# The last steps of a Mamba and feed-forward layer and the first steps of the attention behind it, issued in turns on every engine

## The chip, the cores and the metric

The kernel runs on one core of one Trainium2 chip. The metric is the device time of one execution in microseconds (us); lower is better. Its engines are named as in the profile: PE (matrix products), DVE (vector), ACT (activations), POOL (GpSimd) and SP (it issues the DMAs here).

## What is computed

16 sequences of 512 tokens, width 128, pass through two layers. `_layernorm` has no weights.

```python
x = x + _layernorm(_L0_attn_ref(_layernorm(x)))   # Mamba block: conv, selective scan, gate, out
x = x + _layernorm(_L0_ffn_ref(_layernorm(x)))    # silu(x w1) * (x w2), gelu(. h1), gelu(. h2), w3
x = x + _layernorm(_L1_attn_ref(_layernorm(x)))   # differential attention, 16 score heads of 8
x = x + _layernorm(_L1_ffn_ref(_layernorm(x)))    # 32 experts, 4 chosen, and a shared one
```

## The kernel before, in words

The residual of all 16 sequences stays on the chip (`residual`). Three stages follow one another: `layer0` (Mamba block and feed-forward network), `layer1_attention`, `layer1_experts`. Each is a block of its own with one written program for each engine; between two blocks every engine waits for all others. An engine takes its instructions strictly in the order written.

**layer0.** A loop runs over the sequences in pairs. One step is `NP` = 32 scan positions, or `NT` = 64 half positions `at`. While sequence s is scanned (`drive`, `scan` on DVE, `decay` on ACT, `weigh` on POOL, `gather_y` on PE), the hand-written tables put other work of neighbouring sequences at fixed `at`: `prepare(s + 1)`, `mix_end(s - 1)` (the end of the Mamba block), `feed(s - 1)` and `feed_end(s - 2)` (the feed-forward network, spread over two steps). So after the loop a tail is left: one pass of 64 half positions with `mix_end` of sequence 15, `feed_end` of sequence 14 and `feed` of sequence 15, and one with `feed_end` of sequence 15. The feed-forward network is a serial chain through one PSUM tile `p_ffn`: PE writes a piece, ACT (`f_read`) or DVE (`f_gate`) reads it, and only then does PE write the next. In the order of `feed`: `f_turn` (25), `f_first` pieces 0 to 3 (28, 30, 32, 34), a silu over all four, `f_second` pieces (39, 42, 45, 48) with `f_gate` behind each, `f_hidden1` pieces (51 to 61), a gelu; in `feed_end`: `f_hidden2` pieces (4 to 14), a gelu, `f_third` in two parts (18, 19), then `f_out`, statistics and `f_add` on POOL.

**layer1_attention.** Ahead of its loop it sets constants and prepares two sequences. For a sequence, `prepare2` normalizes (`x_stat`, `x_normalize` on DVE, `rstd` on POOL), turns (`x_turn` on PE) and projects queries and keys (`project_qk`, `qk_copy`), and they are split into three bf16 parts: `part1` and `part2` on ACT, `rest1` and `part3` on POOL. SP saves the parts to HBM (`save`) and loads them back stacked by head (`load`, groups of heads `g`). With that, 64 score tiles are computed in 16 blocks `n` of up to five (`score` on PE, `row_max` on DVE, three PSUM tiles between them), only for their maxima, which are turned (`turn_max`), split (`split_max`) and stacked by DMA (`stack_max`). Ahead of the loop this is done for sequence 0; in the loop for s + 1, beside the transposed scores of s (`score_T`, into `p_scores_T`).

**layer1_experts** is not touched, but its weights `w2` are: `layer1_attention` begins with their load (3.4 MB).

In the table of `feed`, as an example, on PE:

```python
            if at == 25:
                f_turn(s)
            if at in (28, 30, 32, 34):
                f_first(s, (at - 28) // 2)
```

Of the kernel before, what the change touches and what calls it, by code (L numbers as in the profile page):

```python
# [7 lines left out]
F32 = mybir.dt.float32  # L8
# [50 lines left out]

def columns(parts):  # L60
# [23 lines left out]
def layer0(nc, ctx, sems, passed, x_in, w0_in, s0_in, dt_scratch, c_scratch, xr, out, NB):  # L84
# [5 lines left out]
    def sb(name, shape, dtype=F32):  # L90
        return ctx.enter_context(nc.sbuf_tensor(name, shape, dtype))

    def pb(name, shape):
        return ctx.enter_context(nc.psum_tensor(name, shape, F32))
# [29 lines left out]
    dA = sb("decay", [P, RA, T])  # L124
    hs = sb("state", [P, RH, T])
# [11 lines left out]
    a_neg = sb("a_neg", [P, NT])  # L137
    w_taps = sb("w_taps", [P, TAPS, DI])
    w_z = sb("w_z", [P, DI])
    pick_b = sb("pick_b0", [P, NG0, P], BF16)  # L140
# [11 lines left out]
    rnT = sb("rms_normed_T", [P, TAPS - 1 + T])  # L152
    u = sb("u", [P, 2, NH, T])
    z = sb("z", [P, 2, NH, T])
    bsp = sb("b_parts", [P, 2, T], BF16)
    dd = sb("dt_dtu", [P, 2, NH, T])
    dt_rep = sb("dt_rep", [P, 2, 2, T])
    du_rep = sb("dtu_rep", [P, 2, 2, T])
    crep = sb("c_rep", [P, NG0, T])
# [13 lines left out]
    p_dr = pb("p_drive", [P, 2, T])  # L173
    p_b = [pb(f"p_b{k}", [P, T]) for k in range(2)]
# [10 lines left out]
    setup_pe = sem("setup_pe")  # L185
    SETUP_FIRST, SETUP_VEC = 5, 13
# [95 lines left out]
    block = ctx.enter_context(nc.Block())  # L282

    @block.sync
    def _(sp):
# [111 lines left out]
    @block.tensor  # L397
    def _(pe):
# [201 lines left out]
        with pe.Fori(0, NB // 2) as m:  # L600
            for b in range(2):
                s = 2 * m + b
                for j in range(NP):
# [3 lines left out]
                    for at in (2 * j, 2 * j + 1):  # L607
# [11 lines left out]
    @block.scalar  # L619
    def _(act):  # L620
# [201 lines left out]
    @block.vector  # L822
    def _(dve):
# [142 lines left out]
        with dve.Fori(0, NB // 2) as m:  # L966
            for b in range(2):
                s = 2 * m + b
                for j in range(NP):
                    drive(s, b, j)  # L970
                    scan(s, j)
                    for at in (2 * j, 2 * j + 1):
# [5 lines left out]
                        feed(s - 1, at)  # L978
        for at in range(NT):
            mix_end(NB - 1, 1, at)  # L980
            feed_end(NB - 2, at)
            feed(NB - 1, at)
        for at in range(NT):
            feed_end(NB - 1, at)

    @block.gpsimd
    def _(pool):
# [152 lines left out]
        with pool.Fori(0, NB // 2) as m:  # L1140
            for b in range(2):
                s = 2 * m + b
                for j in range(NP):
                    weigh(s, b, j)
                    for at in (2 * j, 2 * j + 1):
# [5 lines left out]
                        feed(s - 1, at)  # L1151
# [1422 lines left out]
```

## Time and profile before

| | |
|---|---|
| median of 3 runs | 4172.75 us (4157.46 to 4176.79) |
| the profiled execution | 4171.08 us, span 4169.3 us |
| mean granted clock of PE, 1 = 2.4 GHz | 0.904 |
| busy shares of the span | PE 87%, DVE 80%, POOL 58%, ACT 57% |

The shares are of the whole span; the change touches one place near its middle, from the end of layer0's loop (about 2137 us from the span's start) to the first transposed score of the attention's loop (2343.2 us). How that stretch runs has to be read from the trace there.

### The profile page before, as it was taken

The page shows a single profiled execution, that of the slowest core. Times are in us where ns is not written, and L with a number is a line of the kernel's source. Part 1 is how long each engine was busy: PE and PEld are TensorE (multiplying, and loading weights), DVE is VectorE, ACT ScalarE, POOL GpSimd, SP SyncE. Part 2 cuts the span into 40 slices and gives each one's busy share as a digit, 9 for nine tenths or more (in the row PEclk, how much of TensorE's full clock was granted, in tenths as well). Part 3 has the DMA queues.
Part 4 walks back from the last instruction along what each step waited for, and adds up shares of the span by engine and source line. Part 5 has one row for each costly group of instructions (what it writes and reads, how often), then busy time and mean ns, then how long its engine had stood idle before and what let it go on. Part 6 is the DMA issues. An engine that isn't in the chain of part 4 may idle for free. (4 is left out here: it accounts for less than half of the span.)

```text
span 4169.3 us, 52633 instructions
## 1 busy us (share of the span) xinstructions
PE 3619.8 (87%) x12456; PEld 1279.6 (31%) x12456; DVE 3346.0 (80%) x5035; ACT 2370.6 (57%) x3622; POOL 2397.8 (58%) x1611
## 2 busy tenths in 40 slices
PE   6888888888888888888874889999999969999998
PEld 2222222222222222222221233333333324444444
DVE  6999999999999999999951888878888856566655
ACT  4767667676667766677641366666666633333332
POOL 3888888888888888888851122212222224444444
PEclk8898998989889899898987799989999879999999
DMA  4111211112111021110111111111111122322231
GB/s 148 62 57 36 71 62 61 57 35 71 62 66 57 31 71 62 66 61 31 66 51 57 60 45 62 40 54 53 40 62 54 40 72 86 121 96 87 88 122 57
DMA packets 146903, 268.68 MB, mean 64 GB/s; under 512 B 16574, under 2 KB 40014, under 8 KB 146286
## 3 DMA queue, kind: packets, MB, share of 16 engines
q1 hardware_dynamic: 146670, 266.62, 19.3%
q14 instruction: 214, 1.75, 0.1%
q8 instruction: 19, 0.31, 0.0%
HBM read 226.23 MB, written 38.34 MB: 63 GB/s over the span
## 5 line engine op out<-in xcount | busy, mean ns | idle before, releaser
L1067 POOL TENSOR_TENSOR state<-state,c_rep 128x1024 f32<-128x1024 f32 x512 | 1202.0, 2362 | 304.3 <-DVE state L915 289.6
L915 DVE TENSOR_TENSOR_SCAN state<-decay,p_drive 128x1024 f32<-128x1024 f32 x512 | 1170.7, 2286 | 60.0 <-DVE p_drive L907 17.7
L1751 DVE TENSOR_REDUCE row_max<-p_scores 128x1 f32<-128x512 f32 x1088 | 685.4, 680 | 158.7 <-PE p_scores L1497 156.7
L1645 ACT ACTIVATE probs_T<-p_scores_T 128x512 f32<-128x512 f32 x1024 | 563.8, 597 | 341.7 <-PE p_scores_T L1515 336.8
L726 ACT ACTIVATE decay<-dt_rep,a_neg 128x511 f32<-128x511 f32 x1030 | 672.1, 711 | 80.5 <-DVE state L915 78.7
L907 DVE TENSOR_TENSOR p_drive<-dtu_rep,p_b 128x1024 f32<-128x1024 f32 x512 | 627.3, 1225 | 61.5 <-issue 17.3
L472 PE MATMUL p_y<-state,w 128*32 128x512 f32 x2064 | 611.9, 675 | 44.3 <-DVE u L886 44.2
L2498 POOL TENSOR_TENSOR gated<-gated,route_rep 128x512 f32<-128x512 f32 x256 | 325.2, 1276 | 304.0 <-ACT gated L2240 297.6
L1497 PE MATMUL p_scores<-k_stack,q_stack 72*128 72x512 bf16 x1088 | 453.0, 429 | 32.3 <-DMA q_stack<-q_k_scratch 19.4
L1515 PE MATMUL p_scores_T<-q_stack,k_stack 75*128 75x512 bf16 x1024 | 412.9, 413 | 56.2 <-DMA q_stack<-minus_max_parts 44.3
L745 ACT ACTIVATE ffn_raw<-p_ffn,w 128x512 f32<-128x512 f32 x208 | 142.5, 685 | 528.8 <-PE p_ffn L532 257.4
L2421 DVE TENSOR_TENSOR hidden<-p_up,gated 128x512 f32<-128x512 f32 x272 | 184.5, 684 | 282.0 <-POOL gated L2498 279.5
L461 PE MATMUL p_b<-b_parts,pick_b 128*128 128x512 bf16 x514 | 210.7, 410 | 199.9 <-DVE p_drive L907 199.6
L2240 ACT ACTIVATE gated<-p_gate 128x512 f32<-128x512 f32 x272 | 162.0, 598 | 353.2 <-PE p_gate L2166 353.0
L1527 PE MATMUL p_out<-probs_T,v_and_one 128*32 128x512 f32 x2048 | 293.6, 647 | 10.7 <-ACT out_T L1650 6.7
L522 PE MATMUL p_ffn<-ffn_gated,w 128*128 128x512 f32 x544 | 275.8, 642 | 27.9 <-DVE ffn_gated L929 25.6
L532 PE MATMUL p_ffn<-ffn_gated,w 128*128 128x512 f32 x576 | 288.9, 637 | 7.3 <-ACT ffn_gated L750 4.2
L2176 PE MATMUL p_down<-hidden,w 128*128 128x512 f32 x550 | 282.4, 595 | 4.5 <-DVE hidden L2421 4.5
L2166 PE MATMUL p_gate<-exp_in_T,w 128*128 128x512 f32 x544 | 280.1, 597 | 0.0
L2169 PE MATMUL p_up<-exp_in_T,w 128*128 128x512 f32 x544 | 278.7, 594 | 0.0
L1888 POOL TENSOR_SCALAR l_rstd<-l_mean_var 128x4 f32<-128x4 f32 x35 | 8.0, 228 | 448.0 <-DVE l_mean_var L1728 448.0
L1515 PEld LDWEIGHTS p_scores_T<-q_stack,k_stack 75*128 75x128 bf16 x1024 | 100.9, 101 | 411.5 <-ACT probs_T L1645 244.3
(230 smaller groups left out, 4583.9 us busy)
## 6 DMA issues: line engine op xcount, KB each, us to landing
route_rep<-route_scratch SPq DMA_DIRECT2D x256, 256.0 KB, 4.7
c_rep<-c_scratch SPq DMA_DIRECT2D x136, 256.0 KB, 3.0
dt_rep<-dt_scratch SPq DMA_DIRECT2D x130, 256.0 KB, 3.1
dtu_rep<-dt_scratch SPq DMA_DIRECT2D x130, 256.0 KB, 3.0
k_stack<-q_k_scratch SPq DMA_DIRECT2D x216, 96.0 KB
q_stack<-q_k_scratch SPq DMA_DIRECT2D x216, 96.0 KB
dt_scratch<-dt_dtu SPq DMA_DIRECT2D x34, 512.0 KB, 3.9
q_k_scratch<-q_k_parts SPq DMA_DIRECT2D x36, 384.0 KB, 2.8
```

What stands on the lines that cost most here:

```text
L472: last = nc.tensor.matmul(p_y[at:at + DL, :], W("gather"), hs[:, (2 * j + k) % RH, :], start=(g == 0), stop=(g == NG0 - 1))
L532: mm = nc.tensor.matmul(p_f[:, :], W("h2", FK, FH)[:, k, m * P:(m + 1) * P], fg[:, k, :], start=(k == 0), stop=(k == FK - 1))
L726: nc.scalar.activation(dA[:, i % RA, 1:], dt_rep[:, k % 2, i % 2, 1:], ACT.Exp, scale=a_neg[:, i:i + 1]).then_inc(decayed.sem, 1)
L907: nc.vector.tensor_tensor(p_dr[:, :, :], du_rep[:, k % 2, :, :], p_b[j % 2][:, :].unsqueeze(1).broadcast_to([P, 2, T]), ALU.mult)\
L915: nc.vector.tensor_tensor_scan(flat(pair(hs, j)), flat(pair(dA, j)), flat(p_dr[:, :, :]), 0.0, ALU.mult, ALU.add).then_inc(scanned.sem, 1)
L1067: nc.gpsimd.tensor_tensor(pair(hs, j), pair(hs, j), crep[:, j % NG0, :].unsqueeze(1).broadcast_to([P, 2, T]), ALU.mult)\
L1497: nc.tensor.matmul(p_s[i % 3][:, :], qs[0:KR, b, h, j * P:(j + 1) * P], ks[0:KR, b, h, :], start=True, stop=True).then_inc(s_ready.sem, 1)
L1515: nc.tensor.matmul(p_st[i % 2][:, :], ks[:, b, h, j * P:(j + 1) * P], qs[:, b, h, :], start=True, stop=True).then_inc(st_ready.sem, 1)
L1527: last = nc.tensor.matmul(p_o[32 * a:32 * a + 32, :], va[:, b, j, g * GH // 2 + a // 2, :], pt[:, (GH * n + a) % RP, :], start=(j == 0), s ...
L1645: nc.scalar.activation(pt[:, i % RP, :], p_st[i % 2][:, :], ACT.Exp).then_inc(exped.sem, 1)
L1751: nc.vector.tensor_reduce(mx[:, j, h:h + 1], p_s[i % 3][:, :], AX.X, ALU.max).then_inc(maxed.sem, 1)
L2498: nc.gpsimd.tensor_tensor(sg[:, k, :], sg[:, k, :], w_rep[:, b % 2, n, :], ALU.mult)\
```

## The change

`layer0` and `layer1_attention` no longer open blocks of their own. Each returns, per engine, a generator: a program that gives control back at its `yield`s. One block runs the two generators of an engine in turns. layer0's yields once at the end of its loop, and then after each of the 128 half positions of its tail. The attention's yields after each of the 32 preparation steps ahead of its loop (turn k below: turns 0 to 15 are `prepare2(0, 0, n)`, turns 16 to 31 are block n = k - 16 of the scores of sequence 0 with `prepare2(1, 1, n)`). `ATT_STEPS[k]` says after how many half positions of the tail turn k is issued.

Tiles that only layer0's loop uses (`decay`, `state`, `p_drive`, `p_b` and others) are allocated from the other side of SBUF and PSUM, and the attention's preparation tiles (`k_stack`, `q_stack`, `p_scores`, `p_misc` and others) lie where they were. SP therefore waits for the last reader of each and sets `loop_over`; every engine's attention program waits for it. Tiles of the attention's loop (`probs_T`, `p_scores_T`, `p_out` and others) lie where layer0's tail still works, so all engines wait for the last residual sum of layer0 (`layer0_over`) ahead of the attention's loop; `w2` is loaded after that. In the attention's preparation, DVE and POOL also take single operations at other turns, and the setting of constants is split in a part ahead of it (`SET_EARLY`) and one behind (`set_for_loop`).

```diff
+ATT_STEPS = [9, 9, 11, 14, 15, 16, 17, 18, 19, 20, 21, 22, 23, 24, 25, 26] + \
+            [28 + 5 * n for n in range(13)] + [92, 96, 100]
+def in_turns(first, second):
+    next(first)
+    done = 0
+    for at in ATT_STEPS:
+        while done < at:
+            next(first, None)
+            done += 1
+        next(second, None)
+    for _ in first:
+        pass
+    for _ in second:
+        pass
...
-    block = ctx.enter_context(nc.Block())
-    @block.sync
-    def _(sp):
+    def sync_program(sp):
...
+        sp.wait_ge(decayed.sem, decayed.at(NB, 2 * LEADP))
+        sp.wait_ge(uz_read.sem, uz_read.at(NB))
+        sp.wait_ge(scanned.sem, scanned.at(NB - 1))
+        sp.wait_ge(b_spread.sem, b_spread.at(NB, 2))
+        sp.wait_ge(du_done.sem, du_done.at(NB))
+        sp.wait_ge(b_split.sem, b_split.at(NB))
+        sp.wait_ge(weighed.sem, weighed.at(NB - 1))
+        sp.wait_ge(gathered.sem, gathered.at(NB - 1))
+        sp.sem_inc(loop_over, 1)
+        yield
...
+        yield
         for at in range(NT):
             mix_end(NB - 1, 1, at, last_step=True)
             feed_end(NB - 2, at)
             feed(NB - 1, at)
+            yield
         for at in range(NT):
             feed_end(NB - 1, at)
+            yield
...
-        sp.dma_start(w2[:, :], w2_in).then_inc(w2_loaded, 16)
...
         stack_max(0, 0)
+        layer0_over(sp)
+        sp.dma_start(w2[:, :], w2_in).then_inc(w2_loaded, 16)
...
         for n in range(BLOCKS):
             prepare2(0, 0, n)
+            yield
         for n in range(BLOCKS):
             prepare2(1, 1, n)
             for i in score_tiles(n):
                 score(0, 0, i)
             prepare1(0, 0, n)
+            yield
+        layer0_over(pe)
+        pe.wait_ge(set_vec, SET_VEC)
+        nc.tensor.matmul(p_o[:, :], ident, pt[:, 0, :], start=True, stop=True).then_inc(set_pe, 1)
...
+        for n in range(BLOCKS):
+            if n == 2:
+                rstd(0, 0, x_stats, x_rstd)
+            if n == 7:
+                rest1(0)
+            if n == 9:
+                part3(0)
+            if n == 12:
+                rstd(1, 0, x_stats, x_rstd)
+            yield
```

The first of two places at which the prediction works: PE, from the third part of the last feed-forward network but one to the first product of the last one. Before (L544 is `f_third`, L496 `f_turn`, L505 `f_first`):

```order
L544 MATMUL p_ffn<-w,ffn_gated 128x128 [waits g2_gelu]
L544 MATMUL p_ffn<-w,ffn_gated 128x128 x15
L496 MATMUL p_ffn<-w,rms_normed 128x128 [waits f3_read,f_norm]
L496 MATMUL p_ffn<-w,rms_normed 128x128 x3
L505 MATMUL p_ffn<-ffn_in_T,w 128x512 [waits f_copied]
L505 MATMUL p_ffn<-ffn_in_T,w 128x512 [waits f1_read] x3
```

In the changed program (L564 `f_third`, L516 `f_turn`, L1537 `score`, L525 `f_first`):

```order
L516 MATMUL p_ffn<-w,rms_normed 128x128 [waits f3_read,f_norm]
L516 MATMUL p_ffn<-w,rms_normed 128x128 x3
L1537 MATMUL p_scores<-k_stack,q_stack 128x512 [waits maxed,qk_stacked0]
L1537 MATMUL p_scores<-k_stack,q_stack 128x512 [waits maxed] x4
L525 MATMUL p_ffn<-ffn_in_T,w 128x512 [waits f_copied]
L525 MATMUL p_ffn<-ffn_in_T,w 128x512 [waits f1_read] x2
L1537 MATMUL p_scores<-k_stack,q_stack 128x512 [waits maxed] x5
L525 MATMUL p_ffn<-ffn_in_T,w 128x512 [waits f1_read]
L1537 MATMUL p_scores<-k_stack,q_stack 128x512 [waits maxed] x5
```

A block of five score tiles, which waits for the stacked queries and keys, now stands ahead of the first `f_first`, and others between the pieces.

The second place: POOL, from the residual sum of the Mamba block of sequence 15 to the scales of its feed-forward network. Before (L1090 the sum, L997 to L1104 `f_scales`):

```order
L1090 TENSOR_TENSOR residual<-residual,layer_out 128x512 [waits mo_var]
L997 TENSOR_SCALAR ln_rstd<-ln_mean_var 128x4 [waits f_norm,f_stats]
L999 TENSOR_TENSOR ln_rstd<-ln_rstd,minus_half 128x4 [waits f_var]
L1102 TENSOR_SCALAR ln_minus_mean<-ln_mean_var 128x4
L1104 TENSOR_TENSOR ln_bias<-ln_minus_mean,ln_rstd 128x4 [waits f_var]
```

In the changed program (L1974 is `rest1`, L1979 `part3` of sequence 0):

```order
L1116 TENSOR_TENSOR residual<-residual,layer_out 128x512 [waits mo_var]
L1974 TENSOR_TENSOR q_k<-q_k,q_k_parts 128x1024 [waits qk_part1]
L1979 TENSOR_TENSOR q_k_parts<-q_k,q_k_parts 128x2x512 [waits qk_part2]
L1023 TENSOR_SCALAR ln_rstd<-ln_mean_var 128x4 [waits f_norm,f_stats]
L1025 TENSOR_TENSOR ln_rstd<-ln_rstd,minus_half 128x4 [waits f_var]
```

Two operations of the attention, each waiting for ACT, stand ahead of `f_scales`.

## Rows read from the trace of the kernel before

**Rows 1.** Windows: us; busy PE, PEld, DVE, ACT, POOL; PEclk; DMA share; GB/s

```profile
62.00:2137.00 2075.00, 1761.80 (x5260) 544.77 (x5260) 1935.05 (x1648) 1394.47 (x1952) 1729.09 (x1056) 0.90 0.17 59
2137.00:2248.40 111.40, 77.26 (x200) 34.13 (x200) 9.44 (x38) 24.70 (x30) 16.79 (x20) 0.82 0.02 5
2248.40:2343.20 94.80, 50.66 (x95) 13.27 (x95) 50.09 (x102) 9.89 (x13) 10.97 (x8) 0.50 0.31 109
```

**Rows 2.** Timeline of PE in layer0's tail: start us, us, engine line op

```profile
2140.74 1.05 PE L472 MATMUL p_y<-state,w 128*32 128x512 f32 x4
...
2146.21 3.70 PE L532 MATMUL p_ffn<-ffn_gated,w 128*128 128x512 f32 x8 [0.78 <-ACT ffn_raw L745]
...
2166.86 2.07 PE L505 MATMUL p_ffn<-ffn_in_T,w 128*128 128x512 f32 x2 [0.69 <-ACT ffn_in_T L738]
...
2185.26 2.07 PE L514 MATMUL p_ffn<-ffn_in_T,w 128*128 128x512 f32 x2 [0.85 <-DVE ffn_gated L929]
...
2191.09 5.41 PE L522 MATMUL p_ffn<-ffn_gated,w 128*128 128x512 f32 x8 [0.84 <-DVE ffn_gated L929]
...
2213.93 5.40 PE L532 MATMUL p_ffn<-ffn_gated,w 128*128 128x512 f32 x8 [4.00 <-ACT ffn_gated L750]
2220.11 3.70 PE L532 MATMUL p_ffn<-ffn_gated,w 128*128 128x512 f32 x8 [0.78 <-ACT ffn_raw L745]
```

**Rows 3.** Timeline of ACT in the same tail

```profile
2155.89 1.91 ACT L750 ACTIVATE ffn_gated<-ffn_raw 128x2048 f32<-128x2048 f32 x1
...
2163.36 1.65 ACT L630 ACTIVATE rms_normed<-residual,ln_bias,ln_rstd 128x128 f32<-128x128 f32 x4 [1.04 <-POOL ln_bias L1104]
...
2179.53 1.91 ACT L750 ACTIVATE ffn_raw<-ffn_raw 128x2048 f32<-128x2048 f32 x1
```

**Rows 4.** Timeline of POOL in the same tail: the start of f_scales

```profile
2161.28 0.23 POOL L997 TENSOR_SCALAR ln_rstd<-ln_mean_var 128x4 f32<-128x4 f32 x1 [1.76 <-issue]
```

**Rows 5.** Timeline of all engines, from layer0's end to the attention's loop

```profile
2240.99 0.60 ACT L711 ACTIVATE layer_out<-p_ffn 128x512 f32<-128x512 f32 x1 [5.55 <-PE p_ffn L544]
...
2243.32 0.23 POOL L997 TENSOR_SCALAR ln_rstd<-ln_mean_var 128x4 f32<-128x4 f32 x1 [74.24 <-DVE ln_mean_var L839]
...
2247.09 1.26 POOL L1097 TENSOR_TENSOR residual<-residual,layer_out 128x512 f32<-128x512 f32 x1 [0.18 <-POOL layer_out L1082]
...
2271.42 1.06 ACT L1628 ACTIVATE q_k_parts<-q_k 128x1024 bf16<-128x1024 f32 x1
...
2275.84 2.12 POOL L1915 TENSOR_TENSOR q_k_parts<-q_k,q_k_parts 128x1024 bf16<-128x1024 f32 x1 [1.17 <-ACT q_k_parts L1632]
...
2290.12 8.57 PE L1497 MATMUL p_scores<-k_stack,q_stack 72*128 72x512 bf16 x15 [19.36 <-DMA q_stack<-q_k_scratch]
...
2331.72 1.02 PE L1506 MATMUL p_misc<-w,row_max 128*16 128x128 f32 x4 [1.19 <-DVE row_max L1751]
...
2343.19 0.60 PE L1515 MATMUL p_scores_T<-q_stack,k_stack 75*128 75x512 bf16 x1 [7.61 <-DMA q_stack<-minus_max_parts]
```

**Rows 6.** DMA issues by line, 2100 to 2380 us: the attention's weights

```profile
w<-w_in SPq DMA_DIRECT2D x1, 337.0 KB, 4.0
```

**Rows 7.** Timeline of blocks of five score tiles with other products between them

```profile
2298.49 1.06 PE L1473 MATMUL p_misc<-w,att_in 128*128 128x128 f32 x4
...
2299.34 2.62 PE L1497 MATMUL p_scores<-k_stack,q_stack 72*128 72x512 bf16 x5
...
2300.01 3.08 DVE L1751 TENSOR_REDUCE row_max<-p_scores 128x1 f32<-128x512 f32 x5 [0.19 <-PE p_scores L1497]
...
2301.76 1.91 PE L1481 MATMUL p_misc<-att_in_T,w 128*128 128x512 f32 x2
```

**Rows 8.** Windows: the granted clock in f_hidden1 and among score tiles

```profile
2197.00:2209.00 12.00, 10.17 (x23) 4.21 (x24) 0.00 (x0) 1.60 (x3) 0.00 (x0) 1.00 0.00 0
2299.00:2307.60 8.60, 8.60 (x18) 2.66 (x17) 6.98 (x12) 1.19 (x2) 0.00 (x0) 0.50 0.13 55
2307.60:2330.00 22.40, 22.24 (x40) 4.01 (x38) 21.74 (x37) 2.71 (x3) 4.24 (x2) 0.50 0.27 91
```

More of the change, by code:

```diff
@@ L1 @@
+from collections import namedtuple
 from contextlib import ExitStack
@@ L171, in layer0 @@
     kept = dd[:, 1, :, :]
-    p_dr = pb("p_drive", [P, 2, T])
-    p_b = [pb(f"p_b{k}", [P, T]) for k in range(2)]
+    p_dr = pb_early("p_drive", [P, 2, T])
+    p_b = [pb_early(f"p_b{k}", [P, T]) for k in range(2)]
     p_y = pb("p_y", [P, T])
@@ L1457, in _, with tensor_program @@
         sp.wait_ge(m_stacked.sem, m_stacked.at(NB))
-    @block.tensor
-    def _(pe):
+        yield
+    def tensor_program(pe):
         prime(pe, "tensor")
+        pe.wait_ge(loop_over, 1)
         pe.wait_ge(loaded, 16)
-        pe.wait_ge(set_vec, SET_VEC)
-        nc.tensor.matmul(p_o[:, :], ident, pt[:, 0, :], start=True, stop=True).then_inc(set_pe, 1)
         def x_turn(s):
@@ L1921, in add @@
             nc.gpsimd.tensor_tensor(X(s), X(s), ao[:, :, :], ALU.add).then_inc(ao_added.sem, 1)
-        def split(s):
-            rest1(s)
-            part3(s)
         def heads(s):
@@ L1933, in finish @@
             add(s)
-        for s in range(2):
-            rstd(s, 0, x_stats, x_rstd)
-            split(s)
+        for n in range(BLOCKS):
+            if n == 2:
+                rstd(0, 0, x_stats, x_rstd)
[3 more added lines that the diff above has]
+                part3(0)
+            if n == 12:
+                rstd(1, 0, x_stats, x_rstd)
+            yield
+        for n in range(BLOCKS):
+            if n == 7:
+                rest1(1)
+            if n == 9:
+                part3(1)
+            yield
+        layer0_over(pool)
         with pool.Fori(0, NB) as s:
@@ L1940, in _ @@
             heads(s - 1)
-            split(s + 2)
+            rest1(s + 2)
+            part3(s + 2)
             finish(s - 1)
@@ L2548, in sandwich_kernel, with _ @@
         xr = whole.enter_context(nc.sbuf_tensor("residual", [P, TJ * (FRONT + B + 2), D], F32))
+        with ExitStack() as lasting, ExitStack() as early:
+            mixer, loop_over, layer0_done = layer0(nc, lasting, early, whole, passed, x_in, w0_in, s0_in, dt_scratch,
+                                                   c_scratch, xr, None, B)
         with ExitStack() as ctx:
-            layer0(nc, ctx, whole, passed, x_in, w0_in, s0_in, dt_scratch, c_scratch, xr, None, B)
-        w2 = whole.enter_context(nc.sbuf_tensor("w2", [P, W2_WIDTH], F32))
-        w2_loaded = whole.enter_context(nc.semaphore("w2_loaded"))
-        with ExitStack() as ctx:
-            layer1_attention(nc, ctx, whole, passed, w2, w2_loaded, w2_in, w1_in, scratch, xr, None, B)
+            attention, w2, w2_loaded = layer1_attention(nc, ctx, whole, whole, passed, loop_over, layer0_done, w2_in,
+                                                        w1_in, scratch, xr, None, B)
+            block = ctx.enter_context(nc.Block())
+            @block.sync
+            def _(sp):
+                in_turns(mixer.sync(sp), attention.sync(sp))
+            @block.tensor
+            def _(pe):
+                in_turns(mixer.tensor(pe), attention.tensor(pe))
+            @block.scalar
+            def _(act):
+                in_turns(mixer.scalar(act), attention.scalar(act))
+            @block.vector
+            def _(dve):
+                in_turns(mixer.vector(dve), attention.vector(dve))
+            @block.gpsimd
+            def _(pool):
+                in_turns(mixer.gpsimd(pool), attention.gpsimd(pool))
         with ExitStack() as ctx:
```

178 lines of the change are left out of this document (106 added, 72 removed).

## The prediction

> **What bounds the kernel now.** The windows by stage come first [rows 1], because the shares of the whole span say nothing about one seam of it. layer0's loop ends at about 2137 us. Its tail runs to 2248.4 and the attention's preparation to 2343.2, where the loop begins with the first transposed score. In the tail's 111.4 us DVE is busy for 9.4, ACT for 24.7 and POOL for 16.8; in the 94.8 us behind it ACT for 9.9 and POOL for 11.0. These are two serial chains with mostly idle engines beside them. The preparation needs sequences 0 and 1 alone, whose residuals are long final, so nothing in the data keeps it behind the tail. What keeps it there is the end of the block.
>
> The timelines show what each chain is made of. In the tail PE writes a piece, waits 0.78 us until ACT has read it, and writes the next [rows 2]. In the preparation the parts of queries and keys take 6.54 us (part1 starts at 2271.42, part3 ends at 2275.84 + 2.12 = 2277.96), and from there to the first score it is 12.16 us (2290.12): the save, the stacked loads and their issue on SP [rows 5]. The 64 score tiles then go at DVE's pace, 0.6 us each. From the maxima (2331.7) to the first transposed score it is 11.5 us [rows 5].
>
> **What is removed.** The attention's loop began 102.2 us after the end of `f_third` of sequence 15 (2240.99 to 2343.19) [rows 5]. Now two chains start there. The longer one: the last score block has four tiles, and DVE has to finish them before it takes the statistics of `f_out`. In a block of five, first score to last maximum takes 2300.01 + 3.08 - 2299.34 = 3.75 us [rows 7]; for four I take 3.0. Then 11.5 us for turning, splitting and stacking the maxima, and 0.3 because DVE takes the statistics ahead of the split: 14.8 us. The shorter one is the residual: 3.0, 1.5 us of statistics, 5.0 us on POOL (2243.32 to 2248.35) [rows 5], constants of 1.1 us and the clearing product of 2 us: 12.6, so it hides, by 2 us. Removed: 102.2 - 14.8 = **87.4 us**.
>
> **What is added ahead of the last feed-forward network.**
> - At the ninth half position, PE waits for the attention's weights. They are issued after the last gather (2140.74 + 1.05) and take 4.0 us [rows 6], so about 2146.9 where the piece started at 2146.21 [rows 2]: 0.7 us, on the chain of sequence 14. ACT and POOL wait there for DVE's early constants, to about 2146; the gate product on POOL ends at 2147.4, ahead of the output product that needs it.
> - The turn of `att_in` lies in the fourth piece of `f_hidden2`, and the query product and its copy lie ahead of ACT's read of that piece: about 1.8 us more. The gelu that ended at 2155.89 + 1.91 [rows 3] ends near 2160.3.
> - Key copy 0.6, then the 6.54 us of parts: `part3` ends at 2167.5. POOL is in order, so `f_scales`, at 2161.28 before [rows 4], starts there: **6.2 us later**. That would put `f_first` at 2173.
> - But the first score block stands ahead of `f_first` on PE, and waits for the stacks until 2167.5 + 12.16 = 2179.7. With the block, 2.42 us on PE (2299.34 to 2301.76) [rows 7], `f_first` begins at 2182.1 where it began at 2166.86 [rows 2]: **15.2 us later** in all.
>
> **What is added from the first `f_first` to the end of `f_third`.** Turns 17 to 27, a block of five tiles each. A block costs PE 2.42 us at the low clock [rows 7]; at the high one its products are half as long, but every tile from the fourth on waits for a maximum, and I take 2.0. Where it fits into an existing wait, that comes off.
> - Turn 17, between pieces: 2.42 - 0.78 = 1.6. Turn 18, behind the last piece: the silu ends only at 2181.44 [rows 3] anyway, so 0.5.
> - Turn 19: DVE must do the block's maxima before it gates piece 1, and PE turns `att_in` of sequence 1 first: 1.06 + 3.75 = 4.8, all of it on the chain [rows 7].
> - Turn 20: query product 1.91 and block 2.42, less the 0.84 that PE waited for DVE: 3.5 [rows 2, 7].
> - Turn 21: key product and block behind piece 0 of `f_hidden1`, 3.0 - 0.78 = 2.2.
> - Turn 22, within a piece: 2.0. Turns 23 and 24, in the gelu's wait of 4.0 us [rows 2]: 5.0 - 4.0 = 1.0. Turn 25: 1.2. Turns 26 and 27, within a piece and within `f_third`: 2.0 each.
>
> Sum: 1.6 + 0.5 + 4.8 + 3.5 + 2.2 + 2.0 + 1.0 + 1.2 + 4.0 = 20.8 us; with the low clock's 2.42 and 1.9 throughout, 24. I take **22**.
>
> ACT's `part1` and `part2`, POOL's `rest1` and `part3` of sequence 1 and SP's loads for it cost nothing: they lie in the 4.5 us periods of a piece, in which ACT is busy for 0.7 and POOL not at all. Without that cover, as in turn 5 to 9 of sequence 0, they would cost 6.5. The load of w2 moves behind `stack_max` on SP; it is first needed by the experts, 1027 us later. The wait for `loop_over` adds no more than the 0.7 above, since w1 is issued behind it. Code inside both loops is as before.
>
> **Sum:** -87.4 + 15.2 + 22 = **-50 us**. The profiled execution took 4171.1, the median is 1.7 above; from the median, 4172.75 - 50 = **4123 us**. About 0.5% (21 us) is what a measurement of this kernel can tell from no change.
>
> **The clock, weighed.** PE held the low level (0.50) from 2170 through all of `f_first` and `f_second`, and rose during the eight gap-free products of `f_hidden1`'s piece 0 (5.41 us, then 3.70 each) [rows 2]. Among score tiles with other products between them PE was busy without a gap for 8.6 us and stayed at 0.50 [rows 8]. So I give blocks in `f_first` and `f_second` no power to raise the clock, and 22 us stands. The Trainium skill, "TensorE: Matmul & The Clock Gate", section "What's actually happening", has throttled as the default and activity as what releases it. By that rule the filled gaps would raise the clock already in `f_first`, and the sum would be some 10 us better, as in rival A. The windows of rows 8 speak against it.
>
> **Rivals.**
> - **A, the clock rises earlier.** From turn 17 on, PE has hardly a gap. If it gets the high level there, six products of `f_first` and `f_second` fall from 2.07 to about 1.1 us, and piece 0 of `f_hidden1` from 5.4 to 3.7: 8 us, and 2 more in the blocks. 4113 us. For it: the gaps of rows 2 are gone. Against it: rows 8. Chance 0.14.
> - **B, the clock falls in `f_hidden1` and `f_hidden2`.** These run at 1.00 with PE busy for 10.2 of 12 us [rows 8]. A score block is thin: its products fill about half of the 2 us. If the clock stays low, a piece takes 7.1 instead of 3.6 us. For seven pieces and `f_third` that is 28 us: 4151, only 0.5% better than before; for half of them, 4137. For it: tiles alone never got more than 0.50 [rows 8]. Chance 0.22, 0.07 of it within 0.5%.
> - **C, slower.** layer0's own tiles lie elsewhere in SBUF and PSUM, in a loop of 2075 us [rows 1]. If that made the scan, the weighing or the products slower by 2.4%, 3.1 us per sequence, the gain would be gone; at 3.5% the time is 4195. No row shows a duration that depends on the place of a tile, and none excludes it. Chance 0.04.
> - **The overlap is not had at all,** since some engine's attention turn waits for the tail's end. The written order excludes it: the only waits for the last residual sum stand ahead of the attention's loop, behind turn 31, so it gets no chance. The interleaving alone cannot eat the gain either, unless each of the 11 blocks cost 6.5 us; the dearest measured combination costs 4.8.
>
> **How the numbers follow.** The forecast has 0.60. Its own uncertainty: the stacks may be there some us sooner or later than 12.16; the blocks are between 20.8 and 24 us; what the in-order queues add unseen may be 10. That gives 4112 to 4138. The low end of the range goes further, for A with faster stacks and for the 15 us by which single runs differ: 4100. The high end holds B for half of the pieces and some more: 4146. Outside are the rest of B and C. Faster by over 0.5%: 0.60 + 0.14 + 0.15 of B + 0.01 of C = 0.90. Within 0.5%: 0.07. Slower: 0.03.
>
> **What the profile of the changed kernel would show.** The first transposed score near 2293 us, and layer0's loop still ending near 2137. The first `f_first` near 2182, after a PE wait of about 7 us that a DMA into `q_stack` ends. `f_scales` behind `part3`. In the second `f_gate` a DVE wait behind five maxima. A clock of 0.50 until `f_hidden1` and of 1.00 in most of it. About 97 us from `f_first` to the last of the 64 maxima, and 12 from there to the loop. The prediction is wrong if the first transposed score starts before 2275 or after 2315, or if the stages outside 2137 to 2343 change by more than a few us.

## The result and the profile after

The changed kernel takes 4134.67 us (median of 7 runs, 4118.9 to 4143.64), the kernel before beside it 4172.6 (7 runs, 4157.46 to 4176.92): ratio 0.9908, 95% interval 0.989 to 0.9926. That is 38 us less, where 50 were forecast. The profiled execution took 4127.15 us, its span is 4125.3.

The windows of the changed kernel, of the same stages as [rows 1] (loop of layer0, up to the first `f_first`, up to the end of `f_third`, up to the first transposed score) and of the attention's loop behind them:

```profile
core 0: us, PE busy (x) PEld busy (x) DVE busy (x) ACT busy (x) POOL busy (x), PEclk, DMA share, GB/s
63.00:2140.00 2077.00, 1744.39 (x5165) 545.37 (x5260) 1935.00 (x1647) 1394.64 (x1951) 1725.78 (x1056) 0.90 0.18 59
2140.00:2185.00 45.00, 28.02 (x100) 15.16 (x100) 12.51 (x55) 11.18 (x16) 18.90 (x21) 0.83 0.21 65
2185.00:2276.00 91.00, 75.54 (x178) 29.52 (x178) 39.52 (x67) 20.12 (x22) 4.24 (x2) 0.78 0.15 48
2276.00:2289.00 13.00, 5.88 (x21) 3.08 (x19) 8.87 (x20) 2.68 (x4) 4.89 (x5) 0.63 0.22 67
2289.00:3315.00 1026.00, 943.21 (x4847) 327.08 (x4845) 853.11 (x1803) 659.28 (x1197) 252.77 (x176) 0.91 0.16 52
```

The timeline of PE in the changed kernel, from the last gather to the first transposed score (L492 gather, L552 `f_hidden2`, L1537 score, L525 `f_first`, L534 `f_second`, L542 `f_hidden1`, L564 `f_third`, L1555 transposed score; columns as in [rows 2]):

```profile
2143.58 1.05 PE L492 MATMUL p_y<-state,w 128*32 128x512 f32 x4
...
2149.52 3.67 PE L552 MATMUL p_ffn<-ffn_gated,w 128*128 128x512 f32 x8 [1.26 <-ACT ffn_raw L767]
...
2183.14 2.60 PE L1537 MATMUL p_scores<-k_stack,q_stack 72*128 72x512 bf16 x5 [8.35 <-DMA q_stack<-q_k_scratch]
...
2185.53 1.91 PE L525 MATMUL p_ffn<-ffn_in_T,w 128*128 128x512 f32 x2
...
2209.43 2.07 PE L534 MATMUL p_ffn<-ffn_in_T,w 128*128 128x512 f32 x2 [1.84 <-DVE ffn_gated L953]
...
2215.25 1.02 PE L534 MATMUL p_ffn<-ffn_in_T,w 128*128 128x512 f32 x2
2217.47 3.70 PE L542 MATMUL p_ffn<-ffn_gated,w 128*128 128x512 f32 x8 [1.20 <-DVE ffn_gated L953]
...
2243.40 6.18 PE L552 MATMUL p_ffn<-ffn_gated,w 128*128 128x512 f32 x8
...
2274.16 1.95 PE L564 MATMUL p_ffn<-w,ffn_gated 128*128 128x128 f32 x16
...
2287.03 2.05 PE L1627 MATMUL p_out<-probs_T,w 128*128 128x512 f32 x2 [4.18 <-DVE minus_lam L1767]
2288.87 0.63 PE L1555 MATMUL p_scores_T<-q_stack,k_stack 75*128 75x512 bf16 x1
```

From the start of the last gather to the first transposed score it was 202.4 us before (2140.74 to 2343.19) [rows 2, 5]. Now it is 145.3 us (2143.58 to 2288.87). I call this stretch the seam. It became **57 us** shorter. So 19 us were given back elsewhere, between the runs' medians, and 13 in the two profiled executions (their spans differ by 44.0).

Little of it was given back in layer0's loop: from its first scan to its last it is 2069.8 us before and 2072.1 now. Behind the last transposed score it is 808.6 us before and 809.4 now. Most went in the attention's loop, whose instructions are the same in both. From first to last transposed score it took 1017.1 us before and takes 1026.7 now.

### The profile page after: what moved, and what is told of

The parts are those of the page before. It is cut to its first block and busy times, and to the rows that moved or that the text cites. A ratio compares the mean times of both kernels' runs of the same rounds, so it can differ in the third digit from the quotient of the medians.

```text
span 4125.3 us, 52532 instructions
## 1 busy us (share of the span) xinstructions
PE 3581.6 (87%) x12360; PEld 1280.4 (31%) x12456; DVE 3347.2 (81%) x5035; ACT 2370.8 (57%) x3622; POOL 2394.6 (58%) x1611
## 5 line engine op out<-in xcount | busy, mean ns | idle before, releaser
L492 PE MATMUL p_y<-state,w 128*32 128x512 f32 x2064 | 611.0, 674 | 73.9 <-DVE u L910 43.9
L1555 PE MATMUL p_scores_T<-q_stack,k_stack 75*128 75x512 bf16 x1024 | 414.1, 414 | 59.0 <-DMA q_stack<-minus_max_parts 47.7
L1537 PE MATMUL p_scores<-k_stack,q_stack 72*128 72x512 bf16 x1088 | 442.7, 422 | 26.0 <-DVE row_max L1804 17.4
L481 PE MATMUL p_b<-b_parts,pick_b 128*128 128x512 bf16 x418 | 172.8, 414 | 195.0 <-DVE p_drive L931 194.7
L542 PE MATMUL p_ffn<-ffn_gated,w 128*128 128x512 f32 x544 | 273.2, 637 | 26.5 <-DVE ffn_gated L953 25.0
L552 PE MATMUL p_ffn<-ffn_gated,w 128*128 128x512 f32 x576 | 292.4, 643 | 3.0 <-ACT ffn_raw L767 2.8
L1555 PEld LDWEIGHTS p_scores_T<-q_stack,k_stack 75*128 75x128 bf16 x1024 | 101.0, 102 | 413.5 <-ACT probs_T L1687 242.6
```

The source lines that it names most:

```text
L492: last = nc.tensor.matmul(p_y[at:at + DL, :], W("gather"), hs[:, (2 * j + k) % RH, :], start=(g == 0), stop=(g == NG0 - 1))
L1537: nc.tensor.matmul(p_s[i % 3][:, :], qs[0:KR, b, h, j * P:(j + 1) * P], ks[0:KR, b, h, :], start=True, stop=True).then_inc(s_ready.sem, 1)
L1555: nc.tensor.matmul(p_st[i % 2][:, :], ks[:, b, h, j * P:(j + 1) * P], qs[:, b, h, :], start=True, stop=True).then_inc(st_ready.sem, 1)
```

## The experiments

All edits are to the changed kernel, unless said otherwise. "Loop" is always the attention's, from first to last transposed score in the profiled execution.

### Again, and with the turns put back in line

Edits: none (after_again, before_again); `ATT_STEPS = [2*NT]*(2*BLOCKS)`, all turns behind layer0's tail (turns_behind); the first 16 turns as they are, then `[2*NT]*BLOCKS`, only the score blocks behind it (scores_behind).

> The changed kernel as it is, for a second profile. In its first profile the first transposed score of the attention came 57 us earlier than before, counted from the end of the first layer's loop (145.3 us behind the last gather's start, before 202.5), but the attention's loop itself took 1026.6 us (first to last transposed score) where it took 1017.1 before, and the median of the runs fell by only 38 us. Theory L (luck of the clock): each step of the attention's loop begins with a wait of about 3 us for the stacked maxima, in which PE's clock falls, and how soon it is back varies; steps of 65 us and of 62 us come in both kernels in varying numbers. Then this profile gives the seam as 145 us again to 2 us, and the loop anything from 1010 to 1035. Theory P (placement): the tiles of the attention's loop lie elsewhere and its steps are slower; then the loop is again 1026 or more. Ratio to before: 0.989 to 0.993 by both.

Measured: ratio 0.9901 (0.9868 to 0.9934), seam 142.0, loop 1033.5 us.

> The kernel before as it is, for a second profile. Theory L: seam 202.5 us again (last gather to first transposed score), attention's loop anywhere from 1010 to 1035 us. Theory P: loop again near 1017, below every one of the changed kernel by 8 us or more.

Measured: 4164.87 us, seam 200.6, loop 1013.0.

> The changed kernel with all 32 attention turns issued behind the first layer's tail (ATT_STEPS all 128): same placement of tiles, same single block, same waits, but no interleaving. Both theories: the seam shrinks only by what one block and the split constants save. DVE is free at the end of its last statistics, 5 us before the residual is added, and needs neither w1 nor the clearing product first, so the first normalization starts about 13 us earlier than before: first transposed score about 190 us behind the last gather instead of 202.5. Theory L: 4160 us, ratio 0.997. Theory P: the loops are slower by 10 to 19 us from the placement alone: 4170 to 4179, ratio 0.9995 to 1.0015, and the attention's loop at 1026 or more.

Measured: ratio **1.0033** (1.0015 to 1.0051), seam 199.1, loop 1041.4. The order of the work is as before, and the kernel is slower than before. The seam was expected at about 190 and is nearly that of before: one block and earlier constants save 1.5 to 3.4 us instead of 12.

> The changed kernel with turns 0 to 15 (normalization, queries and keys, parts, saves and stacked loads) interleaved as they are, but the 16 score turns behind the tail. It prices the interleaving of the score tiles. By the working of the prediction: the last network's f_first starts 6 to 7 us later than before (scales behind part3), not 15, because no score block stands ahead of it; the tail is then not lengthened any more (about 74 us from f_first to the end of f_third); behind it the 64 tiles and products of sequence 1 take about 42 us and the stacking of the maxima 11.5. Seam: 202.5 - 43 = about 160 us, so 15 us more than the changed kernel. Ratio to before 0.992 to 0.995; slower than the changed kernel by 0.3%. If the seam is shorter than the changed kernel's 145, interleaving score tiles with the network was a loss.

Measured: ratio 0.9976 (0.9958 to 0.9993), seam 167.0, loop 1032.1. The last network came out as expected (its `f_first` 5.8 us later than before, 75.3 us from there to the end of `f_third`). Behind it, 59.8 us pass to the first transposed score, where 42 and 11.5 were expected; so the seam is longer than the 160 us expected, and the ratio lies outside 0.992 to 0.995.

The loop is 1013 to 1017 us with the tiles where they lay (two profiles), and 1027 to 1041 with the new placement (four), whatever the order. So luck falls and the placement stays. And the seam divides: the preparation of sequence 0 beside the tail is worth 32 us (199.1 to 167.0), the score blocks between the last network's products 22 to 25 more.

### Which property of the placement

In the kernel before, `q_stack` begins at byte 104448 of each partition and `k_stack` at 137216, both multiples of 512; `minus_max_parts` is at 196864, a multiple of 256. In the changed one they are at 177056, 144288 and 130720, each 160 bytes above a multiple of 256. The edit is an unused tile ahead of the attention's other tiles. Its 416 bytes put all three back at such multiples (176640, 143872 and 130304); its 32 bytes put them at 177024, 144256 and 130688, which are multiples of 128 and not of 256. It moves every tile allocated behind it, not only the three.

```diff
+    sb("pad", [P, 104])        # aligned: 416 bytes
+    sb("pad", [P, 8])          # align64: 32 bytes; before_off32: the same in the kernel before
     st = sb("l1_stats", [P, 2, TJ, 6])
```

> The changed kernel with one unused tile of 416 bytes per partition ahead of the attention's preparation tiles, so that q_stack, k_stack and q_k_parts begin at multiples of 512 bytes and minus_max_parts at one of 64, as in the kernel before; they begin at odd multiples of 32 bytes in the changed kernel. Theory A (alignment: DMAs from and to such tiles are slower, so PE waits longer at the head of a step of the attention's loop and its clock falls more often): the loop, first to last transposed score, goes back from 1027-1034 us to 1013-1018, and the time to about 4115 us, ratio 0.987. Theory B (the placement acts in another way, by banks or neighbours): the loop stays at 1027-1034 and the ratio at 0.990.

Measured: 4103.19 us, ratio **0.9829** (0.981 to 0.9847), loop 1005.6.

> The kernel before with one unused tile of 32 bytes per partition ahead of the attention's tiles, so that all of them begin 32 bytes later, q_stack and k_stack at an odd multiple of 32. The order of the instructions is that of before. Theory A: the attention's loop goes from 1013-1017 us to 1027-1034, the ratio to about 1.004. Theory B: no change, ratio 1.000 within 0.15%, loop 1013-1017.

Measured: 4198.72 us, ratio **1.0057** (1.0039 to 1.0076), loop 1039.8. Theory A holds in both directions, and by more than was expected (4115 us, and a ratio of 1.004): a tile that nobody uses is worth 31 us in the changed kernel, and costs 22 to 24 in the one before (by medians, by ratio).

> The changed kernel with an unused tile of 32 bytes, so that q_stack and k_stack begin at multiples of 64 bytes but not of 512 (177024, 144256). Theory A64 (what costs is a row of the DMA that begins in the middle of 64 bytes): the whole gain of the 416-byte tile is there: ratio 0.983, loop near 1006. Theory A512 (only 512-byte places are fast): 0.990, loop 1027-1034. In between: both, by parts.

Measured: ratio 0.9901 (0.9878 to 0.9923), loop 1036.3. So a place at a multiple of 64 bytes gives nothing, and as these tiles lie at multiples of 128, neither does that.

Where the time goes is seen in the chain that starts a step. PE waits there for the stacked maxima. Who waited for whom, PE alone, within the loop (us in total, times, longest), for before, changed, aligned, before_off32 and align64, in this order:

```profile
PE p_scores_T L1515 <- DMA q_stack<-minus_max_parts: 44.3, 16, 7.6
```
```profile
PE p_scores_T L1555 <- DMA q_stack<-minus_max_parts: 47.7, 15, 4.3
```
```profile
PE p_scores_T L1556 <- DMA q_stack<-minus_max_parts: 36.3, 15, 4.3
```
```profile
PE p_scores_T L1516 <- DMA q_stack<-minus_max_parts: 67.4, 16, 9.3
```
```profile
PE p_scores_T L1556 <- DMA q_stack<-minus_max_parts: 48.6, 15, 4.6
```

Two of the rows hold the first wait ahead of the loop too (7.6 and 9.3 us, the longest). Without it, a wait is 2.4 us in the mean before and 3.9 with the 32 bytes; 3.2 in the changed kernel and 2.4 with it aligned.

The longer waits make up 21.4 of the 22.7 us by which the loop of before_off32 is longer than that of before, but only 11.4 of the 21.1 us between the changed kernel and the aligned one. The other half of these comes behind the waits, at the head of the steps. From the first transposed tile of a step to its 17th it is 17.4 us in the changed kernel and 16.6 in aligned, in the mean of the 15 steps behind the first; in before and in before_off32 it is about 17.4 in both. From the 17th to the last tile it is 41.5 to 41.7 us in the mean in all of them, so the engines' own work is not slower. Here is what the clock does at such a head, in one step of before_off32 and in one of aligned. First the timeline of PE in before_off32, and its windows, of the wait and of what follows:

```profile
2544.51 0.60 PE L1516 MATMUL p_scores_T<-q_stack,k_stack 75*128 75x512 bf16 x1 [2.75 <-DMA q_stack<-minus_max_parts]
2544.91 0.63 PE L1498 MATMUL p_scores<-k_stack,q_stack 72*128 72x512 bf16 x1
```
```profile
2541.50:2544.50 3.00, 0.26 (x4) 0.00 (x0) 0.00 (x0) 0.00 (x0) 0.00 (x0) 0.98 0.38 88
2544.50:2559.00 14.50, 14.49 (x44) 4.03 (x45) 10.40 (x25) 7.10 (x13) 1.27 (x2) 0.53 0.10 31
```

The same two views of aligned, where this wait was 1.61 us:

```profile
2595.94 0.39 PE L1556 MATMUL p_scores_T<-q_stack,k_stack 75*128 75x512 bf16 x1 [1.61 <-DMA q_stack<-minus_max_parts]
2596.18 0.38 PE L1538 MATMUL p_scores<-k_stack,q_stack 72*128 72x512 bf16 x1
```
```profile
2596.50:2611.00 14.50, 13.98 (x70) 4.50 (x67) 14.13 (x35) 9.92 (x19) 1.26 (x2) 1.00 0.10 34
```

After the longer wait the granted clock is 0.53 for 14.5 us, and PE gets 44 products done; after the shorter it is 1.00 and 70 are done. After a wait that let it fall, the first 16 transposed tiles take 16.1 to 18.6 us in aligned instead of 14.3, and up to 23.0 in single steps of before_off32 and align64. The waits lie about where the clock tips. Of 15 in aligned, two (1.61 and 1.67 us) kept it and one (2.51 us) nearly; two others (1.63 and 1.90 us) and the ten over 2 us were followed by slow tiles.

### What holds up the stacked maxima

> The changed kernel, with tiles where it has them, and one edit in the attention's loop: SP issues the last group of stack loads (load g=3 of s+2, six DMAs of 96 KB) only when the three stacked maxima of s+1 have landed. In every profile so far load g=3 starts 2.26 us after the third of these small DMAs was issued, and the first transposed score starts 3.6 us after that issue at best and 4.2 to 6.5 us in most steps of kernels with misaligned stacks. Theory M (the six loads overtake the small DMA in flight and hold it up; misaligned tiles make both longer, so it happens more often): the score starts 3.4 to 3.7 us after the third issue in all steps, PE's wait falls from 2.97 to about 1.6 us per step, the clock stays up more often, the loop falls from 1027-1034 us to 985-1005, ratio 0.983. Rival N (the small DMA itself is slower into a misaligned tile, whatever else is in flight): the wait stays at 2.9 us and the time within 0.2% of the changed kernel's, 0.990.

```diff
                 stack_max(s + 1, 1 - b)
+                sp.wait_ge(m_stacked.sem, m_stacked.at(s + 1))
+                hold(sp)
                 load(s + 2, b, HG - 1)
```

Measured: ratio 0.9915 (0.9884 to 0.9946), loop 1037.1, and the same view of waits:

```profile
PE p_scores_T L1557 <- DMA q_stack<-minus_max_parts: 48.1, 15, 4.0
```

Theory M falls: load g=3 is not what delays them. The time is as theory N has it, but its mechanism is not what the packet records of the trace show. Each of the three small DMAs is 16 packets of 1 KB. In every kernel, 13 of 16 move at once, 1.2 us after the issue, and three stay behind. The nine left over of the three DMAs move together at the end, in the changed kernel from 2.9 to 3.8 us after the third issue in the mean. Until then three 4 KB packets are under way at any time, back to back, some 160 ns each; they belong to the loads g=0 to 2, the last of which SP issued 2.5 to 2.8 us before the first small DMA. The windows of before_off32 and of aligned show it as the DMA share while loads are being issued, then while the small ones are out:

```profile
2531.00:2536.00 5.00, 4.77 (x32) 1.65 (x30) 4.04 (x18) 4.20 (x9) 1.27 (x2) 1.00 0.44 129
2536.50:2539.50 3.00, 2.43 (x14) 0.60 (x13) 2.88 (x4) 2.17 (x4) 0.96 (x1) 1.00 0.20 71
```
```profile
2583.00:2588.00 5.00, 4.77 (x30) 1.84 (x32) 4.05 (x17) 3.89 (x8) 1.27 (x2) 1.00 0.38 129
2589.00:2592.00 3.00, 2.43 (x14) 0.53 (x13) 2.86 (x5) 2.17 (x4) 1.03 (x1) 1.00 0.21 81
```

0.20 of 16 engines is a good three: they still have a queue of loads when the others have none, and three packets of each small DMA stand at its end. Why three, the code suggests: the outermost dimension of a load of `q_stack` has three entries (`broadcast_to([PARTS, ...])`), that of one of `k_stack` has 24 rows, and in the records the 4 KB packets under way change between 12 and 3. That the threes are the loads of `q_stack` is my reading; a packet's record names neither its load nor its engine.

With misaligned tiles that queue is through later: the nine start 4.4 us after the first small issue in before, 4.5 in aligned, 4.9 in the changed kernel and 5.4 in before_off32. The small DMAs' own packets are not it: the other 39 have all started 3.3 us after that issue in each of the four. Two small shares are seen. With misaligned tiles SP issues the first small DMA 0.2 us earlier behind the first load (13.1 to 13.2 us instead of 13.3 to 13.4). And in before_off32 a 4 KB packet takes 162 ns in the mean of the steps' medians, for 159 elsewhere. The rest is open. No run changed the queue either. Issuing the maxima ahead of load g=2, or writing the loads of `q_stack` with another outermost dimension, would do so; neither was tried.

The Trainium skill, "DMA: Bandwidth & Descriptors", section "How a descriptor splits into AXI transactions", says that a transfer is split into transactions of 256 bytes, and that for one which does not start at a multiple of 256 bytes the first begins at the boundary below: the bytes ahead of the start are fetched, not used, and still cost time. The runs agree with it as far as they go: the loop is as slow with the stacks 128 bytes above a boundary (1036.3 us) as with 160 (1026.7 and 1033.5), and fast with them at multiples of 512. A place at a multiple of 256 alone was not tried for the stacks, and no run shows that this splitting is what makes the queue later.

### The clock at the head of a step

```diff
                 weigh_values(s, b, BLOCKS - 1)
+                for k in range(FILL):
+                    nc.tensor.matmul(p_st[k % 2][:, :], W("ident"), w[:, 0:T], start=True, stop=True)
```

> The changed kernel with six extra products (identity by w1, 128x512, into p_scores_T, whose content the next product overwrites; no result is changed) at the end of each step of the attention's loop, where PE waits 2.8 to 3.4 us for the stacked maxima. Theory K (that wait is what makes PE's clock fall to 0.50 at the head of a step, and steps of 65 instead of 62 us are those in which it stays low longer): the granted clock stays at 1.00 across the step's head, each step takes 61 to 62.5 us, the loop 960-990 us instead of 1027-1034, time 4090-4100, ratio 0.980-0.984. Rival: the clock falls by what comes behind it (thin score products that wait for exps), not by the wait: the six products add up to 1 us per step and win nothing, loop 1030-1045.

Measured (FILL = 6): ratio 0.9861 (0.9843 to 0.9879), loop 1013.8. Windows of the extra products and of what follows them:

```profile
2344.80:2350.00 5.20, 5.20 (x16) 2.29 (x13) 0.00 (x0) 0.00 (x0) 0.00 (x0) 1.00 0.35 97
2350.00:2364.40 14.40, 13.88 (x69) 4.61 (x68) 13.49 (x33) 9.21 (x17) 1.27 (x2) 1.00 0.04 15
```

The mechanism is right and the size was not. The clock stays up at the heads of the steps, and all steps but three take 63.5 to 63.7 us, although the tiles lie as in the changed kernel. But the six products take 5.42 us and end 1.7 us after the maxima have landed. So a step is only about 1 us shorter than in the changed kernel, instead of 3: the wait was bought off too dearly.

### Another table of turns

```diff
-ATT_STEPS = [9, 9, 11, 14, 15, 16, 17, 18, 19, 20, 21, 22, 23, 24, 25, 26] + \
-            [28 + 5 * n for n in range(13)] + [92, 96, 100]
+ATT_STEPS = [9, 9, 11, 14, 15, 16, 17, 22, 24, 24, 25, 25, 26, 26, 27, 27] + \
+            [42, 45, 48, 51, 54, 57, 60, 63, 66, 71, 74, 77, 80, 83, 96, 100]
```

> The changed kernel with other numbers in ATT_STEPS: rest1 and part3 of sequence 0 behind f_scales, the first score block behind the first product of f_second instead of ahead of f_first, and every block behind the f_gate of its place. By the sum of my prediction, ahead of f_first only 2.5 us are added instead of 15.2, so f_first starts near 2170 instead of 2185.5; the block of turn 19 no longer puts its maxima ahead of a gate (4.8 us down to 1.6); the blocks in f_second cost 1.6 to 2.0 each, so 14 to 17 us from f_first to the end of f_third. Seam (last gather to first transposed score) 145 down to 125-130, time 4110-4118 us, ratio 0.986. A rival: f_first and f_second are now ready before the stacks, and PE waits for them there instead (part3 is later by some 3 us): then the seam goes to 135 only, ratio 0.988.

Measured: 4113.72 us, ratio 0.9864 (0.9841 to 0.9887), seam 128.0, loop 1030.6. PE's timeline in it:

```profile
2169.66 1.12 PE L525 MATMUL p_ffn<-ffn_in_T,w 128*128 128x512 f32 x2 [0.77 <-ACT ffn_in_T L760]
...
2185.03 2.60 PE L1537 MATMUL p_scores<-k_stack,q_stack 72*128 72x512 bf16 x5 [6.63 <-DMA q_stack<-q_k_scratch]
2187.42 1.91 PE L534 MATMUL p_ffn<-ffn_in_T,w 128*128 128x512 f32 x2
...
2202.13 5.19 PE L542 MATMUL p_ffn<-ffn_gated,w 128*128 128x512 f32 x8
```

`f_first` starts 28.5 us after the last gather, 2.3 later than before, for 2.5 forecast. From there to the end of `f_third` it is 88.7 us, 14.6 more than before (14 to 17 forecast). The rival was at work too: PE waits 6.63 us for the stacks, now behind the first product of `f_second`. It costs little, since `f_first` now runs at the high clock (1.12 us a piece instead of 2.07): PE idled for only 2.2 us ahead of it, not for 8.35.

### Together

> Aligned tiles (416 bytes), the other table of turns and the waiting load g=3 together. If the three act on different waits, their gains add: -31 us and -21 us from the runs of each (4134.7 to 4103.2, to 4113.7), and, by theory M, up to 10 us more for the wait that the alignment alone did not remove: 4075 to 4085 us, ratio 0.976-0.979. If alignment and the waiting load remove the same wait: 4083, 0.978, with the loop at 1005. Theory N: 0.978 too, as the waiting load adds nothing.

Measured: 4092.55 us, ratio 0.9801 (0.9776 to 0.9826), seam 127.8, loop 1017.2. The 4075 to 4085 us expected were missed. Alignment and table add up but for 0.16 points (0.9785 from the single ratios), which is within the intervals; the waiting load adds nothing. The loop is as long as before the change, although the tiles are aligned: the waits are short (2.3 us in the mean of 15), but the first 16 tiles of a step take 17.7 us, for 16.6 in aligned.

> Aligned tiles (416 bytes) and the other table of turns, with two extra products at the end of each step of the attention's loop (no result is changed) instead of six, and load g=3 issued as in the changed kernel. With six, PE was busy there for 5.42 us per step (0.9 each) and the score started some 3.6 us later after the last maximum than it can (13.0 against 9.4 us), but every step kept the high clock. Theory K with aligned tiles: two products (1.8 us) fill the wait of 1.6 to 2.7 us without delaying the score; the clock stays at 1.00 at the head of nearly all steps, a step takes 60.5 to 61.5 us, the loop 965-980, the time 4050-4065, ratio 0.971. Rival: with part of the wait left open, the clock falls as often as without the products: loop 1005-1017, time 4080-4092, ratio 0.978.

Measured: **4063.57 us**, ratio **0.9717** (0.9694 to 0.974), seam 127.7, loop 985.9. Who waited for whom on PE in the loop:

```profile
PE p_scores L1538 <- DVE row_max L1807: 17.0, 41, 0.9
PE p_scores_T L1556 <- ACT probs_T L1690: 8.8, 22, 0.5
PE p_scores_T L1556 <- DMA q_stack<-minus_max_parts: 7.6, 12, 2.3
```

The wait is 7.6 us in all instead of 36.3. From the last transposed tile of a step to that of the next, 13 of 15 steps take between 60.1 and 61.8 us. Longer are the two with the longest waits that are left (1.0 and 2.3 us): 69.8 and 65.3. The loop is 31 us shorter than in best, which has no extra products. This kernel beats the one before by 2.8% and the changed one by some 70 us.

## Why the prediction was right, and where not

**The time and the sign** were in the range: 4134.67 in 4100 to 4146, faster. The first transposed score starts at 2288.87, for 2293 forecast, the first `f_first` at 2185.53, for 2182.

**Removed: 87.4 forecast, 89.4 measured.** From the end of `f_third` (2274.16 + 1.95) to the first transposed score it is 12.8 us where it was 102.2. But the longer of the two chains was mistaken. Timelines of DVE and of POOL in the changed kernel:

```profile
2276.37 2.48 DVE L1804 TENSOR_REDUCE row_max<-p_scores 128x1 f32<-128x512 f32 x4 [0.69 <-PE p_scores L1537]
...
2283.12 1.41 DVE L1818 TENSOR_TENSOR minus_max_parts<-minus_max,minus_max_parts 16x512 bf16<-16x512 f32 x1
2285.83 0.48 DVE L1764 MEMSET probs_T<- 128x512 f32 x1 [1.30 <-POOL residual L1123]
...
2286.78 0.10 DVE L1767 SCALAR_TENSOR_TENSOR minus_lam<-lam_sums 128x1 f32<-128x1 f32 x1
```
```profile
2284.17 1.49 POOL L1123 TENSOR_TENSOR residual<-residual,layer_out 128x512 f32<-128x512 f32 x1 [0.18 <-POOL layer_out L1108]
```

The maxima's chain took at most 10.0 us to the first transposed score, not 11.8: PE did not wait for the stacked maxima. The chain of the residual, the constants and the clearing product (L1627, ahead of the score without a gap) ended last. I had it hidden by 2 us; at 12.8 us it was sized well (12.6), and the other one 2 us too long.

**Ahead of `f_first`: +15.2 forecast, +15.8 measured** (41.95 us behind the last gather instead of 26.12). Each link is there: the gelu 2.2 us later (2.5 forecast), `f_scales` 5.8 later (6.2) and directly behind `part3`, a wait of 8.35 us (7 forecast) that a DMA into `q_stack` ends. One term does not follow from its own numbers: the weights would land at 2140.74 + 1.05 + 4.0 = 2145.8, ahead of the piece at 2146.21, so 0.7 us was not due to them. The piece came 0.5 us later (5.94 us behind the last gather instead of 5.47), because PE waited for ACT, and ACT for DVE's constant `v_and_one`. POOL's timeline:

```profile
2167.80 2.12 POOL L1979 TENSOR_TENSOR q_k_parts<-q_k,q_k_parts 128x1024 bf16<-128x1024 f32 x1 [1.17 <-ACT q_k_parts L1674]
2169.89 0.23 POOL L1023 TENSOR_SCALAR ln_rstd<-ln_mean_var 128x4 f32<-128x4 f32 x1
```

**From `f_first` to the end of `f_third`: +22 forecast, +16.5 measured** (74.1 to 90.6 us). Single turns came as priced: 17 at 1.4 us (1.6), 19 at 4.3 (4.8) with the gate behind five maxima as said, 22, 26 and 27 at 2.0 each. Less than priced were 18 (no cost, 0.5), 20 (2.2 for 3.5) and 21 (0.2 for 2.2). For the last two the clock is the reason. Its windows in `f_first`, in the middle of `f_second`, from `f_second`'s last product on, and in `f_hidden2`'s first piece:

```profile
2186.00:2197.00 11.00, 9.44 (x13) 2.37 (x12) 4.25 (x9) 2.06 (x3) 0.00 (x0) 0.50 0.27 91
2199.00:2213.00 14.00, 11.32 (x19) 4.01 (x19) 7.07 (x12) 2.81 (x3) 0.00 (x0) 0.50 0.00 0
2215.30:2243.00 27.70, 22.63 (x57) 8.05 (x55) 12.62 (x22) 8.02 (x9) 2.12 (x1) 0.98 0.00 0
2243.40:2249.50 6.10, 6.10 (x9) 2.25 (x7) 1.33 (x3) 0.00 (x0) 2.10 (x1) 0.58 0.39 132
```

It rose among score tiles, which I had given no power to raise it, but only behind turn 20: piece 3 of `f_second` took 1.02 us and piece 0 of `f_hidden1` 3.70 instead of 5.41. So rival A came true for its last part. When the clock rises varies from profile to profile: in after_again the last piece of `f_first` took 1.02 us already, and 88.2 us passed from `f_first` to the end of `f_third` instead of 90.6. Of B nothing came true within `f_hidden1` (0.98). At the start of `f_hidden2`, behind ten thin tiles, the clock was down for one piece (6.18 us, 5.40 before). The Trainium skill's rule from "TensorE: Matmul & The Clock Gate", section "What's actually happening", has activity release the clock. The rises among score tiles agree with it, where my reading of [rows 8] had such tiles never raise it; but in the windows above the clock was 0.50 from 2186 to 2213 us, with PE busy for 9.44 of 11 and 11.32 of 14 us, so the 10 us in `f_first` that I had drawn from the rule did not come.

**The step that failed** is one that had no term: "code inside both loops is as before", priced at nothing, and with it the statement that the stages outside the seam change by no more than a few us. Rival C had the right cause, the place of tiles. But it looked for it in layer0's loop, whose tiles moved to the other side and which became only 2.3 us longer, and at a chance of 0.04. It struck in the attention's loop, at a wait for a DMA; that the tiles which DMAs write and read are the ones that matter follows from this wait, not from a run that moved them alone. The prediction's own sign of being wrong, a change of more than a few us outside the seam, came true: 9.6 us between the first two profiles of that loop, 20.5 between the second two. The aligned kernel puts its price at 31 us (4134.7 to 4103.2). Without it the change is worth 73 us (4176.3 to 4103.2): 60 in the seam (142.4 us) and the rest in the loop, which at 1005.6 us is 7 to 11 us shorter than in the two profiles of before. The waits there are as long as before (2.4 us); what is shorter is the first 16 tiles of a step (16.6 us for 17.4), so it is the clock at the heads. In `best`, which is aligned too, it is missing (17.7 us, loop 1017.2). So this last part need not be the alignment's, and some of the 31 us may be of the same kind; the longer waits alone are 11.4 us. The median came 12 us above the forecast as the sum of two errors of opposite sign, a seam better by 7 and a loop worse by 10 to 20. That it stayed in the range is therefore in part luck.

## What to carry to other kernels

A change of the order of work can move tiles as well. Compare the start addresses of every tile that a DMA writes or reads before and after, and time the kernel with the new placement and the old order; without such runs, this change would have passed as one that overlaps badly. A wait of 2 to 3 us at the head of each step can cost more behind it, by the clock, than it lasts (18.5 us for 16 tiles instead of 14.3), and two products that compute nothing paid for themselves there.

## What was not expected of the hardware

- An offset of 32 bytes in the SBUF place of all the attention's tiles, with the same instructions: +0.57%, a loop of 1039.8 instead of 1013 to 1017 us. In the changed kernel, going from 32 bytes to a multiple of 128 changes nothing (1026.7 and 1036.3 us); multiples of 512 for the two stacks take it away (1005.6).
- A DMA of 16 KB in 16 packets waited for the last packets of loads that were all issued 2.5 us or more ahead of it: about three of 16 DMA engines still had work. 13 of its packets were through 1 to 4 us sooner than the other three. The median time to landing over the three small DMAs, 2.8 us aligned and 2.9 not, shows next to nothing of it.
- After an idle time of about 2 us PE's granted clock was 1.00 in some steps and 0.53 in others, for 14 us; with 1.8 us of it filled, only two of 15 steps took over 62 us.
